# Hidden layer of a two-layer graph network: W1 held stationary, so that its result comes out transposed

### What is the reference?

```python
h = relu(layernorm(x))
agg = einsum('bij,bjf->bif', adj, h) / maximum(adj.sum(-1), 1e-6)
x1 = x + relu(concat([h, agg], 2) @ W.T)

h = relu(layernorm(x1))
def hypergraph_conv(x, W, b):            # H = (adj != 0), w = first row of adj
    Dn = 1 / (H @ w)                     # one factor for each node
    Be = 1 / H.sum(axis=nodes)           # one factor for each hyperedge
    return Dn * (H @ (Be * (H.T @ (x @ W.T)))) + b
g = relu(hypergraph_conv(h, W1, b1))     # 512 units
g = layernorm(g) * gamma + beta
out = x1 + h + hypergraph_conv(g, W2, b2)
```

### What was edited?

`hidden` swaps its operands: the blocks of W1 are stationary and uT moves, in 24 matmuls of 256 columns instead of 12 of 512. The result has hidden units on the partitions, which is the layout that `q_raw` needs, so `g_transposed` goes. Three things follow from the layout.

- Dn varies along the columns there. It is multiplied into uT in PSUM (`scale_uT`), from a row that is stored to memory and spread over all partitions by two transfers on SyncE's queue; b1 becomes the bias of the relu, which ScalarE writes back to PSUM.
- The variance is formed from squares of g less a constant shift: ScalarE squares, GpSimd adds the four blocks of units in two additions (`sum_squares`), and TensorE adds over the partitions in two fp32 products of two columns (`square_mean`), which stand behind `R` of the next graph. Two more columns of W2's high part give the mean in `q_raw`.
- `A`, H and B are made one graph further ahead, adj has four buffers instead of two, and `QV` is in two halves, the second behind `y_out`. The lists of the other engines are put in a new order; VectorE takes `aggregate` and `residual` (x1) of the next graph ahead of `final_q`.

```diff
@@ TensorE
             def hidden(g):
...
-                    product(ps_w1(g)[c], three(
-                        lambda f: uT_hi[:, f, part(c)], lambda f: uT_lo[:, f, part(c)],
-                        lambda f: W1_hi[:, f, :], lambda f: W1_lo[:, f, :])).then_inc(w1out_ready, 1)
+                for h in range(2):
+                    if h == 1 and g.plus(-1).exists and not late(g):
+                        pe.wait_ge(qf_ready, g.plus(-1).count(NC))
+                    for j in range(2):
+                        o = 2 * h + j
+                        i = product(ps_g(g)[h][:, j, :], three(
+                            lambda f: W1_hi[:, f, part(o)], lambda f: W1_lo[:, f, part(o)],
+                            lambda f: uT_hi[:, f, :], lambda f: uT_lo[:, f, :]))
+                    i.then_inc(w1out_ready, 1)
...
-            def g_transposed(g_, c):
...
+            def square_mean(g):
+                pe.wait_ge(square_sum_ready, g.count(1))
+                pe.wait_ge(shift_sq_ready, g.count(1))
+                for c in range(NC):
+                    i = pe.matmul(ps_q[c][:, F + 2:F + 4], square_sum[:, part(c)], per_hidden[:, 0:2],
+                                  start=True, stop=True)
+                i.then_inc(square_mean_ready, 1)
...
             def q_raw(g, c):
                 if c == 0:
...
+                elif not late(g):
+                    pe.wait_ge(squares_ready, g.count(NC))
+                q_half(g, c, 0)
+                q_half(g, c, 1)
...
             def step(b):
-                    uT(b)
-                    R(first)
-                    A(first, 0)
-                    hidden(b)
-                    A(first, 1)
-                    y_out(done)
-                    for c in range(NC):
-                        g_transposed(b, c)
-                    QV(ahead)
-                    for c in range(NC):
-                        q_raw(b, c)
+                uT(b)
+                    R(first)
+                    square_mean(done)
+                    A(ahead)
+                    QV(ahead, 0)
+                hidden(b)
+                    y_out(done)
+                    QV(ahead, 1)
+                for c in range(NC):
+                    q_raw(b, c)
@@ VectorE
+            def scale_uT(g):
+                dve.wait_ge(uT_ready, g.count(1))
...
+                dve.tensor_tensor(ps_uT(g)[:, :, :], ps_uT(g)[:, :, :],
+                                  dn_bc[g.slot][:, :].unsqueeze(1).to_broadcast([P, NC, N]),
+                                  ALU.mult).then_inc(uT_scaled, 1)
...
+            def var_3(g):
+                dve.wait_ge(square_mean_ready, g.count(1))
+                dve.wait_ge(shift_sq_ready, g.count(1))
+                for c in range(NC):
+                    i = dve.tensor_scalar(var3[:, c:c + 1], ps_q[c][:, F + 2:F + 3], shift_sq[:, c:c + 1], 0.0,
+                                          ALU.subtract, ALU.max)
...
             step, after the change:
+                    stats_1(next_)
+                    Be_low(ahead)
+                    hT_low(ahead)
+                scale_uT(b)
+                    aggr_1(next_)
+                    degree(first, 0)
+                uT_low(b)
+                    degree(first, 1)
+                    var_3(done)
+                    deg_rec(first)
+                    aggregate(first)
+                    residual(first)
+                    final_q(done, 0)
+                    final_q(done, 1)
+                    stats_2(first)
+                    A_low(ahead, 0)
+                    A_low(ahead, 1)
+                    aggr_2(first)
+                    D_rec(ahead)
+                    V_low(ahead, 0)
+                    D_n(ahead)
+                gT_low(b, 0)
+                    H_T(far)
+                    count_1(far)
+                gT_low(b, 1)
+                    B_e(far)
+                    centre_xT(far)
+                    final_y(done)
+                    V_low(ahead, 1)
@@ ScalarE
+            def relu_g(g, h):
+                act.wait_ge(w1out_ready, g.count(NC, h + 1))
+                for j in range(2):
+                    i = act.activation(ps_g(g)[h][:, j, :], ps_g(g)[h][:, j, :], ACT.Relu,
+                                       bias=b1_s[:, 2 * h + j:2 * h + j + 1])
+                i.then_inc(relu_ready, 1)
...
+            def squares_3(g, h):
+                act.wait_ge(gT_lo_ready, g.count(NC, h + 1))
+                act.activation(squares[:, 2 * h:2 * h + 2, :], ps_g(g)[h], ACT.Square,
+                               bias=neg_shift[:, 0:1]).then_inc(squares_ready, 1)
...
             step, after the change:
+                    shift_squares(done)
+                    hT_high(ahead)
+                    B_low(ahead)
+                uT_high(b)
+                    A_high(ahead, 0)
+                    A_high(ahead, 1)
+                    adj_high(ahead)
+                        q_high(done, c)
+                    V_high(ahead, 0)
+                    Q_copy(ahead, 0)
+                for h in range(2):
+                    relu_g(b, h)
+                    gT_high(b, h)
+                squares_3(b, 0)
+                    h_2(first)
+                    h2_high(first)
+                squares_3(b, 1)
+                    V_high(ahead, 1)
+                    Q_copy(ahead, 1)
+                    Be_high(far)
+                    B_high(far)
@@ GpSimd
+            def sum_squares(g):
+                pool.wait_ge(squares_ready, g.count(NC))
+                pool.tensor_tensor(pair_sum[:, :, :], squares[:, 0:2, :], squares[:, 2:4, :],
+                                   ALU.add).then_inc(pair_sum_ready, 1)
+                pool.wait_ge(pair_sum_ready, g.count(1))
+                pool.tensor_tensor(square_sum[:, :], pair_sum[:, 0, :], pair_sum[:, 1, :],
+                                   ALU.add).then_inc(square_sum_ready, 1)
...
             step, after the change:
+                    rstd_1(far)
+                    rstd_3(done)
+                    adj_low(ahead)
+                    q_low(done)
+                    norm2(first)
+                    x1_b2(first)
+                    h2_low(first)
+                sum_squares(b)
+                    y_part(first)
+                    w_low(far)
```

More of the change, by code:

```diff
@@ L74, in gnn_two_layers_kernel @@
     mean_rows = [nc.dram_tensor(f"mean_rows{i}", [N], F32, kind="Internal").ap() for i in range(2)]
+    dn_rows = [nc.dram_tensor(f"dn_rows{i}", [N], F32, kind="Internal").ap() for i in range(2)]
     with ExitStack() as ctx:
@@ L104, in gnn_two_layers_kernel @@
         x_s = [sb(f"x_s{i}", [P, NC, F]) for i in range(4)]
-        adjT_s = [sb(f"adjT_s{i}", [P, NC, N]) for i in range(2)]
+        adjT_s = [sb(f"adjT_s{i}", [P, NC, N]) for i in range(4)]
         adj_hi, adj_lo = sb("adj_hi", [P, NC, N], F32R), sb("adj_lo", [P, NC, N], F32R)
         mean_bc = [sb(f"mean_bc{i}", [P, N]) for i in range(2)]
+        dn_bc = [sb(f"dn_bc{i}", [P, N]) for i in range(2)]
+        d_row, d_rec_row = sb("d_row", [P, N]), sb("d_rec_row", [P, N])
         stats1, mv1 = sb("stats1", [P, NC, 6]), [sb(f"mv1_{i}", [P, NC, 2]) for i in range(2)]
@@ L183, in gnn_two_layers_kernel @@
         mean_spread = [sem(f"mean_spread{i}") for i in range(2)]
+        dn_stored = [sem(f"dn_stored{i}") for i in range(2)]
+        dn_spread = [sem(f"dn_spread{i}") for i in range(2)]
         x_loaded = [sem(f"x_loaded{i}") for i in range(4)]
         xT_loaded = [sem(f"xT_loaded{i}") for i in range(2)]
-        adj_loaded = [sem(f"adj_loaded{i}") for i in range(2)]
+        adj_loaded = [sem(f"adj_loaded{i}") for i in range(4)]
         y_stored = [sem(f"y_stored{i}") for i in range(2)]
[L188 to L194, removed]
@@ L339, in wab_low, with w2_centre @@
                                    ALU.subtract).then_inc(wab_ready, 1)
-            def w2_centre(o):
-                pool.tensor_tensor(W2c[:, o, :], W2g[:, o, :], w2_mean[:, :], ALU.subtract).then_inc(w2_centred, 1)
+            def w2_centre():
+                pool.wait_ge(w2_mean_ready, 1)
+                pool.wait_ge(w2g_ready, 1)
+                for o in range(HC):
+                    i = pool.tensor_tensor(W2c[:, o, :], W2g[:, o, :], w2_mean[:, :], ALU.subtract)
+                i.then_inc(w2_centred, 1)
             def w2_low():
@@ L650, in fill @@
                 Q_copy(g1, 1)
+                A_high(g1, 0)
+                A_high(g1, 1)
                 cb_copy()
-                B_high(g1)
+                shift_copy()
+                w2_scale()
                 hT_high(g2)
+                uT_high(g0)
+                w2_high()
+                V_high(g2, 0)
+                Q_copy(g2, 0)
+                B_high(g2)
+                relu_g(g0, 0)
+                gT_high(g0, 0)
+                adj_high(g2)
+                relu_g(g0, 1)
+                gT_high(g0, 1)
+                squares_3(g0, 0)
+                h_2(g1)
+                squares_3(g0, 1)
+                h2_high(g1)
```

(188 more changed lines are left out.)

533 lines of the change are left out of this document (260 added, 273 removed).

### Where does the old version spend its time?

How to read it: one execution, slowest core, us unless ns; L and a number is a source line. 1 busy time by engine, 2 the same in 40 slices (tenths; PEclk the granted TensorE clock), 3 DMA queues, 4 the chain that set the end, 5 groups by cost and what they waited for, 6 DMA issues and landing times.

```text
span 494.3 us, 10978 instructions
## 1 busy us (share of the span) xinstructions
PE 481.2 (97%) x3264; PEld 443.6 (90%) x3264; DVE 426.1 (86%) x1326; ACT 382.0 (77%) x992; POOL 323.1 (65%) x506
## 2 busy tenths in 40 slices
PE   6989999999999999999999999999999999999986
PEld 5778999999999999999999999999999999999975
DVE  4787889888889988888988888898888899888875
ACT  2677787788878778888777887877888787788762
POOL 3685666676666677666667666666766667777533
PEclk9899999999999999999999999999999999999999
DMA  8342554535454445344354445534444536532001
GB/s 268 114 76 28 95 94 77 75 69 88 82 90 79 91 68 73 76 92 93 78 76 76 80 86 87 85 82 73 74 85 80 91 89 83 68 63 43 23 23 42
DMA packets 48725, 39.75 MB, mean 80 GB/s; under 512 B 10816, under 2 KB 48064, under 8 KB 48704
## 3 DMA queue, kind: packets, MB, share of 16 engines
q1 hardware_dynamic: 48704, 39.50, 43.7%
HBM read 31.07 MB, written 8.42 MB: 80 GB/s over the span
## 4 chain that ended last, share of the span: by engine, by line
PE 90%; DVE 3%; POOL 2%; ACT 2%; issue 1%; DMA 1%; SPq 0%; DVEq 0%; POOLq 0%; ACTq 0%
PE bank L1048 79%; PE bank L1147 5%; PE bank L1113 3%; PE bank L1107 3%; DMA WabT_raw<-WabT 1%; POOL W_lo L347 1%; POOL W2c L342 1%; DVE hT_lo L726 0%; ACT h L551 0%; ACT W2g L490 0%; DVE g L706 0%; ACT g L535 0%; DVE h_lo L691 0%; DVE gT_lo L691 0%; POOL y L405 0%
## 5 line engine op out<-in xcount | busy, mean ns | idle before, releaser
L377 POOL TENSOR_TENSOR h_lo<-h,h_hi 128x512 fp32r<-128x512 f32 x29 | 37.6, 1296 | 70.9 <-ACT h_hi L557 70.9
L1048 PE MATMUL bank<-W_hi,gT_hi 128*128 128x256 f32 x256 | 72.5, 283 | 1.1 <-DVE gT_lo L691 1.0
L1048 PE MATMUL bank<-W_lo,gT_hi 128*128 128x256 f32 x256 | 72.4, 283 | 0.0
L1048 PE MATMUL bank<-W_hi,gT_lo 128*128 128x256 f32 x256 | 72.4, 283 | 0.0
L535 ACT ACTIVATE g<-g 128x512 f32<-128x512 f32 x64 | 40.5, 632 | 23.5 <-DVE g L706 20.7
L519 ACT ACTIVATE gT_hi<-bank 128x512 fp32r<-128x512 f32 x64 | 38.4, 601 | 25.7 <-PE bank L1147 25.7
L1048 PE MATMUL bank<-Wab_hi,hT_hi 128*128 128x512 f32 x128 | 53.6, 419 | 2.6 <-DVE hT_lo L726 2.6
L706 DVE SCALAR_TENSOR_TENSOR g<-bank,Dn,b_bc 128x512 f32<-128x512 f32 x64 | 48.1, 751 | 6.1 <-PE bank L1048 3.3
L691 DVE TENSOR_TENSOR uT_lo<-bank,uT_hi 128x512 fp32r<-128x512 f32 x32 | 22.1, 691 | 35.2 <-ACT uT_hi L523 35.2
L1048 PEld LDWEIGHTS bank<-W_hi,gT_hi 128*128 128x128 f32 x256 | 49.0, 191 | 3.2 <-issue 1.9
L1048 PE MATMUL bank<-Wab_lo,hT_hi 128*128 128x512 f32 x128 | 51.2, 400 | 0.0
(11 more groups left out here) (133 smaller groups left out, 1759.5 us busy)
## 6 DMA issues: line engine op xcount, KB each, us to landing
x_s<-x SPq DMA_DIRECT2D x32, 256.0 KB
xT_s<-xT SPq DMA_DIRECT2D x32, 256.0 KB
adjT_s<-adjT SPq DMA_DIRECT2D x32, 256.0 KB
out<-y SPq DMA_DIRECT2D x31, 256.0 KB, 2.2
mean_bc<-mean_rows SPq DMA_DIRECT2D x29, 128.0 KB, 4.9
WabT_raw<-WabT SPq DMA_DIRECT2D x2, 256.0 KB, 5.3
W2T_raw<-W2T SPq DMA_DIRECT2D x1, 512.0 KB, 5.5
W1T_raw<-W1T SPq DMA_DIRECT2D x1, 512.0 KB, 6.4
```

The lines of the kernel that those rows point to most:

```text
L377: pool.tensor_tensor(h2_lo[:, :, :], h2[:, :, :], h2_hi[:, :, :].bitcast(F32), ALU.subtract).then_inc(h2_lo_ready, 1)
L1048: i = pe.matmul(out_[:, 0:rhs.shape[-1]], lhsT, rhs, start=n == 0, stop=n == len(pairs) - 1)
```

### How long did it take before?

| | |
|---|---|
| time, median of 3 | 496.75 us |
| profiled execution | 496.4 us, its span 494.3 us |
| TensorE matmul busy | 481.2 us (97% of the span), 3264 matmuls |
| TensorE weight loads busy | 443.6 us (90%) |
| VectorE busy | 426.1 us (86%) |
| ScalarE busy | 382.0 us (77%) |
| GpSimd busy | 323.1 us (65%) |
| granted TensorE clock, mean | 0.996 of full speed |
| chain that ended last | TensorE 90%, VectorE 3%, GpSimd 2%, ScalarE 2% |

### What was predicted before the run?

TensorE was taken to bind at 14.59 us a graph; 0.87 saved less 0.09 and 0.3 gave about 14.1, but a ring of some 14.5 left 3 us gained in all: 493 us, range 481 to 507.

### Did it help?

The edit cost 41.2% of the run time.

The changed kernel takes 701.18 us (median of 4 runs) against 496.14 us: 1.412 times as long, with an interval of 1.405 to 1.419. (Some runs of a kernel take a few per cent longer than its others; ratios and intervals are formed from the faster runs alone and can differ a little from the quotient of the medians.) Its profiled execution has a span of 698.9 us.

A forecast was written before the change was run, and what follows sets the result against it.

The forecast's parts named there:

- summed up four engines: Per graph of 14.59 us before: TensorE busy throughout, VectorE 13.01, ScalarE 11.82, GpSimd 9.94; after the change none over its period.
- TensorE's floor: TensorE's work per graph: falls by 0.87 - 0.09 - 0.3 = 0.48 to about 14.1 us, if nothing else binds.
- the two small products of the squares: Two small fp32 products on TensorE, put at about 0.3 us a graph, estimated from the eight fp32 transposes.
- The ring of ScalarE and VectorE: From uT's split through x1, q, V, relus, squares, next B and hT back to uT's scaling: some 14.5 us a graph.
- The second half of `q_raw`: On TensorE, claimed to wait now for the second square; no size given for the wait.
- the 0.87 us of the transposes: Removing TensorE's eight transposes saves 0.87 us a graph; most of the gain was expected to be eaten.
- The way to the other side: Same ring takes 14.9 us through underpriced waits between engines, giving 506 us; chance of slower overall 0.38.

### Why was the prediction wrong?

**The main cause.** The time went to two small transfers a graph, which the change adds to SyncE's queue: the store of Dn's row to memory in 256 pieces of 4 bytes, and its spread over 128 partitions. Without them, everything else of the change in place, the kernel took 1.035 times the kernel before (1.024 to 1.047), where the change as it is took 1.467 times on the same chip. Added alone to the kernel before, they made it 1.335 times as long (1.317 to 1.352).

**The step that failed.** The prediction summed up four engines (TensorE, VectorE, ScalarE, GpSimd), found none over its period, and walked the ring that they form. It gave the new store and spread no price: they are in no sum and on no ring of it, without a reason, and the queue was not among the resources that it added up. In the kernel before the store of y landed in 2.2 us; with Dn's transfers in the queue it lands in 8.2. In the trace of the changed kernel y's store is issued at 332.06 us, 5.4 us after Dn's, and until about 336.3 less than 10 GB/s are moved. The Trainium skill ("DMA: Bandwidth & Descriptors", Specifications) puts the size that a transfer needs for full rate at 512 bytes or more. The rate of this stretch, under 10 GB/s behind pieces of 4 bytes, agrees. The Trainium skill ("DMA: Bandwidth & Descriptors", Queues, rings and completion order) says that each DMA engine takes the descriptors of a ring in order. The late start of y's store agrees with that.

**The price could be read before the change.** The kernel before already sends one store of this form a graph, the means' (SyncE's issues in its trace):

```profile
201.82 0.36 SPq L247 DMA_DIRECT2D mean_rows<-mv  x1
...
212.49 0.34 SPq L252 DMA_DIRECT2D mean_bc<-mean_rows  x1
```

From its issue to that of the spread, which waits for it, 9.3 to 10.7 us pass in four graphs between 187 and 241 us. Two such stores, one behind the other, are some 19 to 21 us, an estimate, and a graph had 14.59. In the changed kernel they do follow each other closely: the means' goes out at 316.82, Dn's at 326.70, the means' at 336.51, and the means' lands after 10.7 us (median). From one issue of the means' store to the next (mean from 150 us to the end of the loop, or to 600) the changed kernel takes 21.2 us, and 22.7 when it was run again; with four y buffers 21.3, with y's store ahead of Dn's 22.1, with `w_low` ahead of `y_part` 23.1, and the kernel before with Dn's transfers added 21.1. The three kernels with one such store a graph take 14.5 (the kernel before), 15.1 and 15.0 (the changed kernel without Dn's transfers, with two and with four y buffers). So the period goes with the number of these stores and hardly with the order of the work. That the two stores fill the queue is read from these traces; no run changed the form of the store alone.

**How the queue reaches TensorE.** GpSimd's `y_part` of graph b+1, which writes a y buffer, waits for the store of y of graph b-1, and `w_low` and `rstd_3`, for which TensorE's `A` and VectorE's q wait, stand behind it in GpSimd's list. The changed trace goes round in 20.5 us: `y_part`, `w_low`, `A`, half of `QV`, half of `hidden`, the relu, VectorE's list to `final_y`, 8.2 us of store, `y_part`. With a landing of 2.2 us the same ring would be 20.5 - 6.0 = 14.5 us, an estimate. Both orders of work have this wait on a store of y two graphs back; the kernel before had slack there. Cutting this one ring is not enough: with four y buffers the changed kernel still took 1.274 times the kernel before (1.242 to 1.307), as VectorE then waited for x, whose load stands behind the spread of Dn in SyncE's list. Moving y's store ahead of Dn's left its landing at 8.6 us, and moving `w_low` ahead of `y_part` left the wait for `rstd_3` (one run each, 724.58 and 758.18 us beside 546.73 for the kernel before).

**TensorE's floor was right.** The prediction put TensorE's own work at about 14.1 us a graph, with 0.3 for the two small products of the squares. Without Dn's transfers, and with four y buffers, TensorE is busy for 14.24 us of a graph, and the two products, four matmuls in the trace, take 0.36 (from 201.77 to 202.13).

**The ring of ScalarE and VectorE was close, and the gain from it was not there.** It was walked at 14.5 us and measured at 14.69, in one graph of the kernel without Dn's transfers and with four y buffers. The second half of `q_raw` waits 0.45 us for the second square, as forecast; the ring closes through that half and `uT`, not through hT as it was walked. But 14.69 is above the 14.59 of before, the mean graph took 15.0, and that kernel took 1.026 times the kernel before (1.016 to 1.036). The order of the work would thus have eaten the 0.87 us of the transposes even without Dn's transfers. What makes up all of the 2.6% isn't settled; some of it may be the load of x, which stands on the chain of the next graph with 8.76 us; that graph took 14.96 us.

**The way to the other side was not the one taken.** For a slower kernel the prediction named a ring of engine waits of 14.9 us, and 506 us. Without Dn's transfers the kernel came out near that, at 15.0 us a graph and 1.026 times; that is 13 of the 205 us lost, an estimate from 0.026 of 496. The rest came by way of the queue, which the prediction does not name.

**The clock added to it.** In the changed kernel TensorE stands still from 317.2 to 321.4 us (0.01 us busy), and in the 3.9 us that follow the granted clock is 0.58 of the 2.4 GHz, that is, mostly the lower level of 1.2 GHz (us of the stretch, busy times by engine, granted clock, share of the DMA engines, GB/s):

```profile
317.20:321.40 4.20, 0.01 (x2) 0.01 (x1) 2.71 (x9) 0.08 (x1) 1.55 (x3) 1.00 0.99 240
321.40:325.30 3.90, 3.90 (x14) 3.33 (x15) 1.96 (x8) 2.14 (x6) 3.26 (x6) 0.58 0.37 46
```

The 512-column matmuls of `QV` start every 0.43 us there and every 0.23 us later. Half of `QV` lies on the ring, so for its six matmuls this is about 1.2 us in such a graph, an estimate, and it stands right behind the wait.

**What stays open.** The store in 4-byte pieces and the spread were only taken out and put in together. How much each costs alone, and how much comes from SyncE's waits between them, was not separated; that it is mostly the store is read from its 10 us and the low rate meanwhile.

### What carries over to other kernels?

When a change sends even 1 KB by way of memory, price it as a load on the queue and not only as a latency of its consumer: read in the trace at hand how long a transfer of the same form takes to land, add such times up for a graph, read the landing times of the transfers that share the queue, and ask which engine's list waits for one of them. An engine sum that shows slack everywhere says nothing about a queue that isn't in it. Here a wait on a buffer two graphs back was free with a landing of 2.2 us and lay on the chain with one of 8.2.

### What did the runs show of the hardware?

A tenth more bytes made the kernel before a third slower: two more transfers a graph, of 1 KB and 128 KB, took it from 39.75 to 43.72 MB and to 1.335 times its time. With the same two transfers the landing of a 256 KB store rose from 2.2 us to 8.2 in the changed kernel. A store of 1 KB in 256 pieces of 4 bytes took 9.3 to 10.7 us in four graphs of the kernel before (to the issue of the spread that waits for it), 10.7 (median) for the means' in the changed kernel, and 11.0 for Dn's in the kernel before with it added. The kernel before, whose queue holds one such store a graph, took from 496 to 547 us (medians) in three series of runs, the last two on different chips; the reason was not looked into.
